# The first layer's query and key weights loaded from ScalarE's queue

**Profiler page.** How to read it: one execution, slowest core, us unless ns; L and a number is a source line. 1 busy time by engine, 2 the same in 40 slices (tenths; PEclk the granted TensorE clock), 3 DMA queues, 4 the chain that set the end, 5 groups by cost and what they waited for, 6 DMA issues and landing times.

```text
span 143.8 us, 3939 instructions; the slowest of 8 cores (141.4 to 143.8 us)
## 1 busy us (share of the span) xinstructions
PE 132.9 (92%) x1492; PEld 120.7 (84%) x1492; DVE 106.6 (74%) x271; ACT 101.0 (70%) x336; POOL 59.8 (42%) x100
## 2 busy tenths in 40 slices
PE   5999999999999999999999979999999999899720
PEld 5999998888979989989999969999798898688610
DVE  3141352884897887897988978467997999999993
ACT  3358999798399596537886858998795891961320
POOL 1305388989256605808230855200324372012310
PEclk9999999999999999999999999999999999999995
DMA  3999992000000000000000000000000001001012
GB/s 85 209 320 285 300 306 39 5 0 2 5 2 5 0 0 5 0 2 5 0 0 0 5 0 2 0 0 5 0 5 0 7 0 73 5 0 66 12 75 73
DMA packets 3619, 6.83 MB, mean 47 GB/s; under 512 B 528, under 2 KB 1808, under 8 KB 3472
## 3 DMA queue, kind: packets, MB, share of 16 engines
q1 hardware_dynamic: 3456, 6.56, 15.4%
q10 hardware_dynamic: 144, 0.02, 0.1%
HBM read 5.52 MB, written 1.05 MB: 46 GB/s over the span
## 4 chain that ended last, share of the span: by engine, by line
PE 67%; DVE 24%; issue 4%; ACT 3%; POOL 0%; DVEq 0%; POOLq 0%
PE psum L737 55%; PE psum L740 12%; DVE pT L582 3%; DVE negmax L569 3%; DVE row L665 2%; DVE row L673 2%; DVE stats L640 2%; DVE rsquare L652 1%; DVE outT L608 1%; DVE rsquare L650 1%; DVE inverseT L600 1%; DVE row L661 1%; DVE turned L596 1%; DVE rstd L654 1%; DVE inverse L599 1%
## 5 line engine op out<-in xcount | busy, mean ns | idle before, releaser
L484 ACT ACTIVATE expS<-psum,negmax 128x128 f32<-128x128 f32 x128 | 36.2, 418 | 3.8 <-DVE negmax L569 3.8
L358 POOL TENSOR_TENSOR loT<-xT,hiT 128x256 fp32r<-128x256 f32 x24 | 17.4, 738 | 31.1 <-ACT hiT L435 30.9
L582 DVE SCALAR_TENSOR_TENSOR pT<-adjT,psum 128x512 f32<-128x512 f32 x32 | 21.1, 679 | 10.8 <-PE psum L740 10.8
L569 DVE TENSOR_REDUCE negmax<-psum 128x4 f32<-128x512 f32 x32 | 20.3, 680 | 7.4 <-PE psum L737 7.4
L740 PE MATMUL psum<-ident,expS 128*128 128x128 f32 x128 | 17.9, 275 | 0.0
L740 PEld LDWEIGHTS psum<-ident,expS 128*128 128x128 f32 x128 | 14.4, 141 | 1.3 <-issue 0.4
L409 POOL TENSOR_TENSOR loT<-outT,hiT 128x256 fp32r<-128x256 f32 x8 | 5.8, 733 | 21.3 <-ACT hiT L525 21.3
L435 ACT ACTIVATE hiT<-xT 128x256 fp32r<-128x256 f32 x24 | 9.5, 418 | 3.5 <-DMA xT<-xT_in 2.0
L385 POOL TENSOR_TENSOR xT<-xT,outT 128x256 f32<-128x256 f32 x8 | 5.7, 731 | 11.2 <-DVE outT L608 11.2
L737 PE MATMUL psum<-pT,picks 128*32 128x256 f32 (+1 forms) x144 | 8.6, 361 | 1.0 <-DVE pT L582 1.0
L737 PE MATMUL psum<-kT,qT 32*128 32x128 f32 x256 | 9.4, 283 | 0.0
(11 more groups left out here) (185 smaller groups left out, 389.5 us busy)
## 6 DMA issues: line engine op xcount, KB each, us to landing
xT<-xT_in SPq DMA_DIRECT2D x4, 256.0 KB, 6.8
w<-w_in SPq DMA_DIRECT2D x1, 1024.0 KB, 12.5
w<-w_in SPq DMA_DIRECT2D x1, 769.0 KB, 8.6
out<-row SPq DMA_DIRECT2D x3, 256.0 KB, 2.0
adjT<-adjT_in SPq DMA_DIRECT2D x4, 128.0 KB, 9.2
adj<-adj_in SPq DMA_DIRECT2D x4, 128.0 KB, 9.8
w<-w_in SPq DMA_DIRECT2D x1, 512.0 KB, 10.1
w0v<-w0v_in SPq DMA_DIRECT2D x1, 258.0 KB, 4.3
```

The costliest lines, as they stand in the source:

```text
L358: start(eng.tensor_tensor(loT[q][:, n], xT[q][:, n], hiT[q][:, n].bitcast(fp32), ALU.subtract))\
L484: last = start(act(expS[:, t % EXPS, m, :], tiles[:, n, m // G, m % G, :], ACT.Exp, bias=negmax[:, n, m:m + 1]))
L569: start(eng.reduce_max(negmax[:, n, :], tiles[:, n].rearrange("p c g j -> p (c g) j"), axis=AX.X, negate=True)).then_inc(done[kind], 1)
L582: start(eng.scalar_tensor_tensor(out=pT[:, t % OUTS].rearrange("p c g i -> p c (g i)"), in0=merged(adjT[q][:, :, :]), scalar=least, in1=ps ...
```

**Starting point.**

| what | value |
|---|---|
| time, median of 3 runs | 145.45 us (145.38 to 145.51) |
| the profiled execution: its time | 145.31 us |
| the profiled execution: span of its slowest core, core 3 | 143.8 us |
| spans of cores 0 to 7 | 141.7, 142.1, 141.8, 143.8, 142.5, 143.3, 141.4, 143.4 us |
| busy on core 3: TensorE, VectorE, ScalarE, GpSimd | 92%, 74%, 70%, 42% |
| chain that ended last: TensorE, VectorE | 67%, 24% of the span |
| moved in the first four slices of 3.6 us | 85, 209, 320, 285 GB/s |
| `xT` load of 256 KB, issue to landing | 6.8 us (median of 4) |
| `w0v`, `w0q`, `w0k` loads of 258, 256, 256 KB | 4.3, 5.9, 6.2 us |
| `columns` load of 15.5 KB, from ScalarE's queue | 3.4 us |

**Reference program.**

```python
Q = (x @ W_q + b_q).reshape(B, N, H, hd)          # H = 8 heads, hd = 32
K = (x @ W_k + b_k).reshape(B, N, H, hd)
V = (x @ W_v + b_v).reshape(B, N, H, hd)
scores = jnp.einsum('bihd,bjhd->bhij', Q, K) / jnp.sqrt(jnp.float32(hd))
a = x @ w_g[:D]
c = x @ w_g[D:]
scores = scores + (a[:, :, None] + c[:, None, :] + b_g + jnp.log(adjacency + EPS))[:, None, :, :]
attn = jax.nn.softmax(scores, axis=-1)
out = jnp.einsum('bhij,bjhd->bihd', attn, V).reshape(B, N, D)
return out + x
```

**Change tried.** The sync engine no longer issues the loads of `W0q` and `W0k`. ScalarE issues them right behind the column vectors, on its own queue. Sizes, semaphores and all waits stay as they were.

```diff
@@ sync engine
             load(xT[0][:, :, :, :], xT_in[0], xT_loaded[0])
             load(W0v[:, :, :], w0v_in, w0_loaded["V"])
-            load(W0q[:, :, :], w0q_in, w0_loaded["Q"])
-            load(W0k[:, :, :], w0k_in, w0_loaded["K"])
             load(xT[1][:, :, :, :], xT_in[1], xT_loaded[1])
             load(adjT[0][:, :, :], adjT_in[:, part(0), :], adjT_loaded[0])
@@ ScalarE
             eng.preload_act_table_set("natural_log_exp_and_others")
             eng.dma_start(columns[:, :], columns_in).then_inc(columns_loaded, 16)
+            eng.dma_start(W0q[:, :, :], w0q_in).then_inc(w0_loaded["Q"], 16)
+            eng.dma_start(W0k[:, :, :], w0k_in).then_inc(w0_loaded["K"], 16)
             act = eng.activation
```

**Forecast.** TensorE on core 3, working without a break from 1.68 us, was taken to set the time; 145.45 us plus 0.1 for the value weights' low part gave about 145.55, predicted as 145.6 us, range 145.0 to 146.7.

**Effect.** New time over old: 1.0113, so slower.

The changed kernel takes 147.01 us, median of 4 runs (146.83 to 147.14), against 145.44 us for the kernel before (145.38 to 145.51). The ratio is 1.0113, with a 95% interval of 1.0101 to 1.0126: 1.6 us slower. Executions in which cores of one die ran at a granted clock of 0.82, 158 to 159.5 us long, are left out of every time here.

What follows compares the result with a forecast made beforehand.

Steps and rivals of the forecast that it cites:

- the query weights are no limit on the slowest core: Core 3's start: query high part done at 8.57 us, first wanted by TensorE at 10.40, so 1.83 us of slack.
- the gain that the prediction saw for a core like core 1: Core 1 waited 0.38 us for the query weights; earlier landing helps it, hidden because its span is 142.1 against 143.8 us.
- ScalarE's two issues fit in its idle time: Issuing both loads takes ScalarE about 0.8 us by estimate, within its idle time ahead of its first copy, costing nothing.
- Full sharing just uses up this slack: Core 3's value weights may land about 1.1 us later before TensorE stops; sharing with 256 KB at 209 GB/s takes 1.2.
- the 0.1 us counted for it: The only cost in the sum: 0.1 us for the low part of the value weights, added to 145.45 us.
- The price of a late start: Strongest slower case: value weights land at 7.94 us, high part 0.9 late, faster pace later, about 146.6; slower chance 0.38.

**Why the prediction was wrong.**

The prediction was 145.6 us (145.0 to 146.7), nearly no change; measured were 147.01 us. The main cause of the 1.6 us is that the value weights, whose load was not touched, land 1.9 us later on average (5.3 against 3.4 us from issue), because 256 KB of query weights now travel beside them instead of behind them. TensorE then stands still for them, or for the high and low part made from them, and works longer at its slower pace. With nothing moved and only an unused copy of these 256 KB loaded from ScalarE's queue, the kernel took 146.72 us against 145.20 us for the kernel before taken beside it.

**That the query weights are no limit on the slowest core was right.** It had 1.83 us of slack, and the timelines of the changed kernel mark no stop for them on any core. They do not even land sooner: at 7.38 us on average before and at 7.35 us after (over the cores), although they are issued 0.46 us earlier. So the gain that the prediction saw for a core like core 1 was not there either. The key weights land 1 us later, at 9.29 against 8.33 us.

**That ScalarE's two issues fit in its idle time was right.** They take 0.45 us each and end at 2.5 us; its first copy starts at 3.8 to 4.4 us on every core, when the features have landed.

**"Full sharing just uses up this slack": this step failed, and the 0.1 us counted for it is the term that was mis-sized.** Measured were 1.6 us in place of the 0.1. The delay of the value weights was taken as 256 KB at the 209 GB/s of one slice of one core, 1.2 us, and set against the 1.1 us of slack of core 3. Measured were delays of 0.6 us (core 3) to 3.5 us (core 5, from 3.2 to 6.7 us). Part of that spread is in the rate: core 5 moved 161 GB/s in that slice (3.6 to 7.2 us), against 220 before the change, while the mean over the eight cores hardly fell, from 215 to 212. Why core 5 got less is not shown. And the metric is the slowest of eight cores: core 3 was not the one that got the longest delay. On core 5 TensorE idled 1.67 us in three stops. The Trainium skill, page "DMA: Bandwidth & Descriptors", section "Issuing engines are not separate DMA queues", says that transfers from different issuing engines run on the same 16 DMA engines and interleave. The trace agrees: value and query weights, issued at 1.49 and 1.51 us on two queues, landed on core 5 after 6.7 and 6.9 us.

**The cores with time to spare were left out.** The prediction looked at core 3, which was at the slower pace from the start. In the profiled execution of the changed kernel seven cores had reached the faster pace when they came to the value weights, and five of them lost it again behind stops of 0.43 to 1.67 us, with a granted clock of 0.50 to 0.57 in a stretch of 2 us. Core 5, the slowest, is one of the five. In the kernel before no core lost it.

**The price of a late start: named only in the rival.** The prediction said that if the value weights landed at 7.94 us, TensorE would idle in its slow stretch and its faster pace come later, for 146.6 us, 1.15 us more. That is near the mechanism that was measured, but the sum did not use it. They landed at up to 8.2 us, and the low part, which is made only after the high part, was wanted and late as well. From the slowest core before (core 3) to the slowest after (core 5), the first product with the low part starts 1.37 us later (9.62 against 8.25), and the stretch from there to the turn of the bias columns, behind which both kernels take 131 us to the end, takes 4.96 instead of 4.63 us, 0.33 us more, with a granted clock of 0.56 to 0.59 over 4 us. Together this is 1.70 us, and the spans differ by 1.8 us. On core 7, the second slowest, which was at the slower pace from the start, the shares are the other way round: the waits cost 0.41 us, and the slow pace, which lasted until 13.4 instead of 10.0 us, 1.24 us. The Trainium skill, page "TensorE: Matmul & The Clock Gate", Part 1, says of TensorE's clock that "the default state is throttled, and activity releases the throttle". What core 5 shows agrees: right behind its first stop a pair of identity products takes 0.49 us at a granted clock of 1.00, and from 9.6 us on the granted clock is 0.56 and pairs of 258 columns take 0.63 us instead of 0.40.

**The rivals.** That ScalarE's queue costs by itself is not needed: with the value weights issued behind the query weights on the sync engine's queue, and nothing new on ScalarE's, the kernel took 147.46 us. A small share of it is not excluded. That the loads which moved ahead on the sync engine's queue crowd the value weights falls with two runs: the unused extra load left that order as it was and cost 1.0%; and with the two loads issued from ScalarE only from about 4 us on, the value weights landed after 3.0 to 4.1 us again. That last kernel took 152.5 us all the same, since then the query weights were late and TensorE waited 2.7 to 5.6 us for them. Both loads were moved, but the query weights alone are enough: moved without the key weights, they gave 146.69 us.

**What stays open.** How the 1.6 us divide between the lateness and the pace was read from traces, not isolated. One more filler product of 128 columns while the high part is copied brought the loss from 1.13% to 0.69%, which speaks for the pace, though its four executions spread by 1.1 us. With five more copies on ScalarE ahead of that of the value weights and all transfers as before, one core with the faster pace stopped for 1.24 us and reached the turn of the bias columns 2.0 to 2.8 us later than such cores do in the kernel before; the kernel took 145.46 us, as that core had time to spare. What a stop costs a core that is still at the slower pace was not priced. Nor is it shown why the same change delays the value weights of one core by 0.6 us and those of another by 3.5 us.

**What to carry to other kernels.**

At the start of a kernel the loads compete for one set of transfer engines, and a second queue mostly changes who shares with whom. Here the query weights were wanted later than the value weights, and put on a second queue they took their share from the load that was wanted first. A load that is wanted later is better left behind the urgent one, unless that one's slack covers the delay on every core; the mean rate is a poor guide to it (1.2 us reckoned, 0.6 to 3.5 us measured). And a stop of TensorE at the start can cost more than its own length, where it brings the slow pace back (2.0 to 2.8 us for stops of 1.24 us on one core) or prolongs it. A core with time to spare can lose it that way.

**What the runs showed of the hardware that was not expected.**

A load issued late on a second queue was not served at an even share. With the query and key weights issued from ScalarE from 4.43 us on, the first 256 KB landed by 15.04 us on core 4, after 10.6 us; on the other cores it took 8.1 to 9.6 us. The core moved 252 GB/s from 4.4 to 15.0 us, so about 2.7 MB passed, of which these two loads are 0.52 MB. The Trainium skill, page "DMA: Bandwidth & Descriptors", section "Queues, rings and completion order", says that each DMA engine goes round between the queues that have work, packet by packet. By that, and at 252 GB/s, an estimate is about 2 us for 256 KB with as much from the other queue, and a start-up of some 3 us as the first loads show. The trace does not agree with turns of equal bytes; what set the order was not tried.

A granted clock near 1 does not say that TensorE was at its faster pace. In the changed kernel core 7 has 1.00 in every stretch from 7.6 to 13.6 us, but pairs of 256 columns of 0.63 us until 13 us, against 0.40 us after. Its mean granted clock over the span, 0.993, is the highest of the eight cores, and its span the second longest. In these traces the column shows only a fall after the first rise, as the 0.56 of core 5. The windows of TensorE in the changed kernel, core 7:

```profile
9.60:11.60 2.00, 2.00 (x11) 2.00 (x11) 0.72 (x3) 1.65 (x7) 0.00 (x0) 1.00 1.03 348
11.60:13.60 2.00, 2.00 (x12) 2.00 (x11) 0.08 (x2) 0.84 (x3) 0.95 (x4) 1.00 0.91 266
```

There are 11 and 12 instructions in these two stretches, and 10 and 12 in the stretches of core 5 with 0.56 and 0.59. The pace of a stretch is read from the length of like products first.
